# An attention and expert block on one core: h_lo moved to GpSimd, a third chunk of lag, weight splits in pieces

## The chip, the cores and the metric

One NeuronCore of a Trainium2 chip runs the whole program. The metric is the time of one execution on the device in microseconds (us). Five engines work side by side and meet at semaphores: TensorE (PE, whose weight loads are listed as PEld), VectorE (DVE), ScalarE (ACT), GpSimd (POOL) and SyncE (SP), which issues the DMAs.

## The reference

The input has 8 rows of 512 tokens with 128 features. The program first does a block of attention with 16 heads between two norms. Then comes the part that the change touches: every token goes through all eight experts.

```python
x = x + _layernorm(attention(_layernorm(x)))
xn = _layernorm(x)
g = einsum('bsh,ehf->ebsf', xn, w_gate)          # 8 experts, 128 -> 512
u = einsum('bsh,ehf->ebsf', xn, w_up)
h = silu(g) * u
expert_out = einsum('ebsf,efh->ebsh', h, w_down) # 512 -> 128
cw = router_probs * gate_weights                 # two softmaxes over the experts
cw = cw / (sum(cw) + 1e-9)
x = x + _layernorm(einsum('ebsh,bse->bsh', expert_out, cw))
```

## The kernel before

The attention stage ends at about 376 us; its last row's closing work (the norm after attention, the second norm, the router and the gates) is carried into the expert stage and done there in small steps, one per chunk, next to the first expert.

The expert stage is the function `experts`. A **unit** is one row of 512 tokens in one expert: 64 units, in the order expert 0 rows 0 to 7, expert 1 rows 0 to 7, and so on. Tokens lie along the free dimension. A unit has four **chunks** j, each 128 of the 512 hidden features. Each product is made of three matmuls in the format fp32r: operands are split into a high and a low part (hi and lo), and hi by hi, lo by hi and hi by lo are summed in PSUM. A chunk is therefore nine matmuls of 512 columns: three for gate, three for up (`up`, L1208), three for down (`down`, L1222).

What one chunk passes through:

- TensorE fills a gate and an up bank (two of each, in turn).
- ScalarE takes silu of gate (`silu`, L1272) into `act_g`.
- VectorE multiplies it with up (`times`, L1340): h.
- ScalarE copies h to the rounded `h_hi` (`high`, L1279), always after the silu of the next chunk.
- VectorE subtracts, `h_lo = h - h_hi` (`low`, L1347), after the product of the next chunk.
- TensorE does the down matmuls two chunks behind the up matmuls; the third of them reads `h_lo`.

After the fourth chunk VectorE weighs the down bank with the token's gate (`weigh`, L1361, weights in `cwb`, loaded by DMA for one expert at a time) into the single buffer `term`, and GpSimd adds it to `acc` (`add`, L1434). In the last expert that sum goes to `fin` instead (L1432).

Weights are double buffered. SP loads the raw weights of the expert after next; once per expert, in unit 0, ScalarE rounds all 1536 columns (`w_hi`, L1300) and GpSimd subtracts (`w_lo`, L1466) for the next expert. TensorE waits for `w_split` at the start of an expert.

In the last expert each finished row goes through a norm: TensorE transposes `fin` back (`rows`, L1254), ScalarE copies the bank to `row` (L1307), VectorE takes statistics (L1371 to L1385) and a first guess of the reciprocal root (L56), GpSimd does three Newton steps of four operations on 128x4 numbers and a shift (`newton`, L1442 to L1450), ScalarE normalises (L1315), GpSimd adds the residual (L1456), and SP stores the row.

Every engine runs its instructions in the order in which they are written. `walk` (L1105) writes that order: the first expert is unrolled, the middle six run in loops of two units, the last expert is unrolled for three units and looped for the rest.

Of the kernel before, what the change touches and what calls it, by code (L numbers as in the profile page):

```python
# [44 lines left out]
FIN_STEPS = 4  # L45
NEWTON_WAITS = 4 * NEWTON_STEPS
# [992 lines left out]
def experts(nc, B, T, C, E, F, NT, FT, NTOK, sem, keep, x_all, xn2_hi, xn2_lo, ident, w_hi, w_lo,  # L1039
# [3 lines left out]
    M, last_row, cw_stored, xn2_split = tail  # L1043

# [3 lines left out]
    with ExitStack() as ctx:  # L1048
# [9 lines left out]
        R = M[0]  # L1058
        cwb = sb("cwb", [P, 2, NTOK])
        acc = sb("acc", [P, NU + 1, T])  # L1060
        act_g = sb("act_g", [P, 2, T])
        h = sb("h", [P, FT, T])
        h_hi = sb("h_hi", [P, FT, T], F32R)
        h_lo = sb("h_lo", [P, FT, T], F32R)
        term = sb("term", [P, T])
        fin = sb("fin", [P, T])
        row = sb("row", [P, 2, NT, C])
        rown = sb("rown", [P, NT, C])
        res = sb("res", [P, NT, C])
# [5 lines left out]
        nhvar = sb("nhvar", [P, 2, NT])  # L1075
        nmean = sb("nmean", [P, 2, NT])
        nshift = sb("nshift", [P, 2, NT])
        three_halves = sb("three_halves", [P, NT])
# [8 lines left out]
        guess_ready = sem("guess_ready")  # L1087
# [5 lines left out]
        fin_ready = sem("fin_ready")  # L1093
        rows_ready = sem("rows_ready")
        row_copied = sem("row_copied")

        res_ready = sem("res_ready")
        zeroed = sem("zeroed")

        res_free = sem("res_free")  # L1100
        vec = Progress(sem("vec_steps2"))
        pool = Progress(sem("pool_steps2"))
        out_view = out.rearrange("b (j p) c -> p b j c", p=P)

        def walk(eng, start, unit, finish):  # L1105

            def units(e, par, peeled):  # L1110

                for t in range(peeled):
                    unit(e, par, t, t % 2)
                if peeled == NU:
                    return
                with eng.Fori(0, (NU - peeled) // 2) as k:
                    unit(e, par, k * 2 + peeled, 1)
# [12 lines left out]
            finish()  # L1130
# [18 lines left out]
        def before_unit(step, e, t, *args):  # L1149

            step(e - 1, NU - 1, FT - 1, *args) if isinstance(t, int) and t == 0 else step(e, t - 1, FT - 1, *args)
# [9 lines left out]
        def _(sp):  # L1161
            def start(e, par):
# [15 lines left out]
                sp.wait_ge(w_split, e)  # L1178
# [9 lines left out]
            with sp.Fori(0, NU) as f:  # L1188
                sp.wait_ge(res_ready, f + 2)
                sp.dma_start(out_view[:, bass.ds(f, 1)].rearrange("p b j c -> p (b j) c"),  # L1190
                             res[:]).then_inc(res_free, 16)
            sp.wait_ge(res_free, 16 + 16 * NU)

        @block.tensor
        def _(pe):
# [30 lines left out]
            def start(e, par):  # L1226
                pe.wait_ge(w_split, e + 1)

            def unit(e, par, t, d):
                if is_first_expert(e) and t == NU - 1:  # L1230
                    pe.wait_ge(xn2_split, B + 1)
                for j in range(FT):
# [4 lines left out]
                    if j == 1 and is_last(e) and known(t, 2):  # L1237
                        rows(t - 2)
                    if j >= 2:
                        down(e, par, t, d, j - 2)  # L1240
                    elif not is_first(e, t):

                        if isinstance(t, int) and t == 0:
                            down(e - 1, 1 - par, NU - 1, 1, j + 2)
                        else:
                            down(e, par, t - 1, 1 - d, j + 2)

            def rows(f):

                pe.wait_ge(fin_ready, f + 1)  # L1250
                if known(f, 1):
                    pe.wait_ge(row_copied, f)
                for j in range(NT):
                    mm = pe.transpose(R[:, j * P:(j + 1) * P], fin[:, j * P:(j + 1) * P], ident[:])  # L1254
                mm.then_inc(rows_ready, 1)

            def finish():
                down(E - 1, 1, NU - 1, 1, 2)
                down(E - 1, 1, NU - 1, 1, 3)
                rows(NU - 2)  # L1260
# [5 lines left out]
        def _(act):  # L1266
# [7 lines left out]
            def high(e, t, j):  # L1274
                n = chunk(e, t, j)
                act.wait_ge(h_done, n + 1)
                if known(n, FT):
                    act.wait_ge(down_done, n - FT + 1)
                act.activation(h_hi[:, j], h[:, j], ACT.Copy).then_inc(hi_done, 1)  # L1279

            def unit(e, par, t, d):
                for j in range(FT):
                    silu(e, t, j)
                    if j >= 1:
                        high(e, t, j - 1)
                    elif not is_first(e, t):
                        before_unit(high, e, t)
# [3 lines left out]
                    if j == 2 and is_last(e) and known(t, 2):  # L1291
                        copy_rows(t - 2, d)
                    if j >= 2 and is_last(e) and known(t, 3):
                        normalise(t - 3, 1 - d, j - 2)
                    if j == FT - 1 and isinstance(t, int) and t == 0 and not is_last(e):

                        if known(e, 1):
                            act.wait_ge(down_done, chunk(e, 0, 0))
                        act.wait_ge(w_loaded[1 - par], 24 * (e + par) + 48)
                        act.activation(w_hi[:, 1 - par], raw_w[:, 1 - par], ACT.Copy).then_inc(w_hi_done, 1)  # L1300
# [4 lines left out]
            def copy_rows(f, d):  # L1305
                act.wait_ge(rows_ready, f + 1)
                act.activation(row[:, d].rearrange("p j c -> p (j c)"), R[:], ACT.Copy).then_inc(row_copied, 1)  # L1307

            def normalise(f, d, half):

                if half == 0:
                    act.wait_ge(rstd_ready, f + 1)
                    act.wait_ge(res_ready, f + 1)
                for j in range(2 * half, 2 * half + 2):
                    ins = act.activation(rown[:, j], row[:, d, j], ACT.Identity, bias=nshift[:, d, j:j + 1],  # L1315
                                         scale=rstd[:, d].bitcast(F32)[:, j:j + 1])
# [3 lines left out]
            def finish():  # L1320
                high(E - 1, NU - 1, FT - 1)
                for f, d in ((NU - 2, 0), (NU - 1, 1)):
                    if f == NU - 2:
                        normalise(f - 1, 1, 0)
                        copy_rows(f, d)
                        normalise(f - 1, 1, 1)
                    else:
                        copy_rows(f, d)
                    normalise(f, d, 0)
                    normalise(f, d, 1)  # L1330
# [4 lines left out]
        def _(ve):  # L1335
            def times(e, t, j):
                n = chunk(e, t, j)
                ve.wait_ge(silu_done, n + 1)

                ve.tensor_tensor(h[:, j], act_g[:, j % 2], U[j % 2][:], ALU.mult).then_inc(h_done, 1)  # L1340

            def low(e, t, j):
                n = chunk(e, t, j)
                ve.wait_ge(hi_done, n + 1)
                if known(n, FT):
                    ve.wait_ge(down_done, n - FT + 1)
                ve.tensor_tensor(h_lo[:, j], h[:, j], h_hi[:, j].bitcast(F32), ALU.subtract).then_inc(lo_done, 1)  # L1347

            def weigh(e, par, t, d):

                u = e * NU + t
                first_rows = isinstance(e, int) and e == 0 and isinstance(t, int) and t < NU - 1
# [3 lines left out]
                if is_last(e) and known(t, 1):  # L1356
                    ve.wait_ge(fin_ready, t)
                elif known(u, 1):
                    ve.wait_ge(acc_done, u)
                cws = cwb[:, par, bass.ds(t * T, T)]  # L1360
                ve.tensor_tensor(term[:], D[d][:], cws, ALU.mult).then_inc(term_done, 1)  # L1361
# [4 lines left out]
            def stats_of(f, d):  # L1366

                vec.start(f * FIN_STEPS)
                ve.wait_ge(row_copied, f + 1)
# [164 lines left out]
```

## Time and profile before

| | |
|---|---|
| median of 3 runs | 1003.42 us (1002.17 to 1004.25) |
| profiled execution, its span | 1003.0 us |
| TensorE busy (matmuls, ends modelled) | 893.7 us, 89% |
| VectorE / ScalarE / GpSimd busy | 711.2 / 613.4 / 235.1 us |
| mean granted TensorE clock | 0.962 |
| DMA | 28.15 MB, 28 GB/s over the span |

Busy time is a union of durations, and the durations of matmuls overlap: a matmul of 512 columns is shown with about 0.40 us while the next starts 0.23 us after it. A number in square brackets at the end of a row of the timeline is the engine's idle time just before it and what ended that. The expert stage covers the slices from the 16th of 40 on.

### The profile page before, as it was taken

The numbers are of one execution on the slowest core, as the hardware profiler recorded it, in microseconds if no ns is written. First come the engines' busy times: TensorE is split into PE (matmuls) and PEld (weight loads), VectorE is DVE, ScalarE is ACT, GpSimd is POOL, SyncE is SP. The second block draws the span as 40 slices with busy tenths as digits, with TensorE's granted clock in tenths as the row PEclk, the third lists the DMA queues.
The fourth block names the chain that finished last, engine by engine and source line by source line (L and its number), as shares of the span: only waits on it lengthen the run. The fifth ranks groups of instructions, "written<-read, shape, count | busy, mean of one in ns | idle before, by whom it ended". The sixth has DMA issues, their size and how long they took to land. (4 is left out here: it accounts for less than half of the span.)

```text
span 1003.0 us, 16663 instructions
## 1 busy us (share of the span) xinstructions
PE 893.7 (89%) x4803; PEld 563.1 (56%) x4803; DVE 711.2 (71%) x1624; ACT 613.4 (61%) x945; POOL 235.1 (23%) x294
## 2 busy tenths in 40 slices
PE   2499899999989988898899999999999999999990
PEld 1224333343333326676677777777777777777760
DVE  7765867869677564786677777677777677777882
ACT  2298988979889884354455555455454555555662
POOL 7233030220303003111211212112112112111665
PEclk9599999999999999899899999999999999999995
DMA  5000000000000004501410410401602402300001
GB/s 162 1 1 1 1 0 0 0 0 0 0 0 0 1 4 72 77 1 34 95 41 1 76 40 9 88 18 19 96 0 30 85 0 39 44 0 1 22 21 42
DMA packets 49103, 28.15 MB, mean 28 GB/s; under 512 B 1328, under 2 KB 47024, under 8 KB 49072
## 3 DMA queue, kind: packets, MB, share of 16 engines
q1 hardware_dynamic: 49072, 27.77, 14.5%
q8 instruction: 15, 0.25, 0.1%
q14 instruction: 16, 0.13, 0.0%
HBM read 25.54 MB, written 2.23 MB: 28 GB/s over the span
## 5 line engine op out<-in xcount | busy, mean ns | idle before, releaser
L1272 ACT ACTIVATE act_g<-gate 128x512 f32<-128x512 f32 x256 | 152.9, 597 | 281.4 <-PE up L1208 281.2
L1340 DVE TENSOR_TENSOR h<-act_g,up 128x512 f32<-128x512 f32 x256 | 175.7, 686 | 157.9 <-ACT act_g L1272 157.5
L522 ACT ACTIVATE probs<-scores 128x1024 f32<-128x1024 f32 x256 | 252.4, 1029 | 45.7 <-PE scores L375 44.0
L1347 DVE TENSOR_TENSOR h_lo<-h,h_hi 128x512 fp32r<-128x512 f32 x256 | 218.5, 853 | 0.0
L1434 POOL TENSOR_TENSOR acc<-acc,term 128x512 f32 (+1 forms) x56 | 72.5, 1294 | 417.8 <-DVE term L1361 417.8
L1279 ACT ACTIVATE h_hi<-h 128x512 fp32r<-128x512 f32 x256 | 160.0, 625 | 3.2 <-DVE h L1340 3.2
L389 PE MATMUL pv<-probs,V 128*32 128x512 f32 x1024 | 137.6, 610 | 0.0
L1222 PE MATMUL down<-h_lo,w_hi 128*128 128x512 f32 x256 | 108.9, 425 | 23.0 <-DVE h_lo L1347 22.3
L375 PE MATMUL scores<-QK 64*128 64x512 bf16 x512 | 100.2, 389 | 11.1 <-ACT probs L522 8.7
L375 PEld LDWEIGHTS scores<-QK 64*128 64x128 bf16 x512 | 25.0, 92 | 150.4 <-ACT probs L522 92.0
L1222 PE MATMUL down<-h_hi,w_hi 128*128 128x512 f32 x256 | 104.2, 407 | 3.8 <-ACT h_hi L1279 3.8
L1208 PE MATMUL gate<-xn_hi,w_hi 128*128 (+1 forms) x256 | 103.5, 404 | 1.3 <-PEq L145 1.0
L1208 PE MATMUL gate<-xn_hi,w_lo 128*128 (+1 forms) x256 | 102.7, 401 | 0.0
L1222 PE MATMUL down<-h_hi,w_lo 128*128 128x512 f32 x256 | 102.7, 401 | 0.0
L1208 PE MATMUL gate<-xn_lo,w_hi 128*128 (+1 forms) x256 | 102.0, 399 | 0.0
L1208 PE MATMUL up<-xn_hi,w_lo 128*128 (+1 forms) x256 | 101.9, 398 | 0.0
L1208 PE MATMUL up<-xn_hi,w_hi 128*128 (+1 forms) x256 | 101.6, 397 | 0.0
L1208 PE MATMUL up<-xn_lo,w_hi 128*128 (+1 forms) x256 | 101.4, 396 | 0.0
L1222 PEld LDWEIGHTS down<-h_lo,w_hi 128*128 128x128 f32 x256 | 49.0, 191 | 57.8 <-DVE h_lo L1347 48.1
L610 POOL TENSOR_TENSOR rot_a<-qkv,rope_g 128x256 f32<-128x256 f32 x32 | 27.1, 847 | 223.7 <-ACT qkv L514 223.6
L413 PE MATMUL side<-ident_bf,stack 128*128 128x128 bf16 x512 | 39.7, 226 | 27.6 <-DVE stack L786 25.5
L1208 PEld LDWEIGHTS gate<-xn_hi,w_hi 128*128 128x128 f32 x256 | 49.0, 191 | 18.8 <-issue 10.8
(126 smaller groups left out, 1139.0 us busy)
## 6 DMA issues: line engine op xcount, KB each, us to landing
cwb<-expert_weights SPq DMA_DIRECT2D x6, 2048.0 KB, 29.4
cwb<-expert_weights SPq DMA_DIRECT2D x2, 1792.0 KB, 35.5
x_all<-in_x SPq DMA_DIRECT2D x8, 256.0 KB, 4.1
raw_w<-in_w_gate SPq DMA_DIRECT2D x8, 256.0 KB, 28.1
raw_w<-in_w_up SPq DMA_DIRECT2D x8, 256.0 KB, 11.4
raw_w<-in_w_down SPq DMA_DIRECT2D x8, 256.0 KB, 10.1
out<-res SPq DMA_DIRECT2D x8, 256.0 KB, 2.3
cwb<-expert_weights SPq DMA_DIRECT2D x2, 256.0 KB, 7.4
```

Source lines behind the costliest of these rows:

```text
L375: mm = pe.matmul(S[half % 2][:, a * T:(a + 1) * T], QK[rows, pair, 1, i * P:(i + 1) * P], QK[rows, pair, 0, :], start=True, stop=True)
L389: mm = pe.matmul(O[g % 2][VCOLS * j:VCOLS * (j + 1), :], V[:, i, 4 * g + j, :], probs[:, n % 2, j * T:(j + 1) * T], start=(i == 0), stop=( ...
L413: mm = pe.transpose(bf[:, s, j * P:(j + 1) * P], src, ident_bf[:])
L522: act.activation(probs[:, n % 2, c * 2 * T:(c + 1) * 2 * T], S[half % 2][:], ACT.Exp, bias=1.0, scale=SCALE).then_inc(probs_ready, 1)
L610: gp.tensor_tensor(rot_a[:, j].rearrange("p (h d) -> p h d", d=HD), qk.rearrange("p (h d) -> p h d", d=HD), cos, ALU.mult)
L1208: mm = pe.matmul(bank[j % 2][:], w[:, par, k, cols], xs[part], start=(m == 0), stop=(m == 2))
L1222: mm = pe.matmul(D[d][:], w[:, par, 2, cols], part[:, j], start=(j == 0 and m == 0), stop=(j == FT - 1 and m == 2))
L1272: act.activation(act_g[:, j % 2], G[j % 2][:], ACT.Silu).then_inc(silu_done, 1)
L1279: act.activation(h_hi[:, j], h[:, j], ACT.Copy).then_inc(hi_done, 1)
L1340: ve.tensor_tensor(h[:, j], act_g[:, j % 2], U[j % 2][:], ALU.mult).then_inc(h_done, 1)
L1347: ve.tensor_tensor(h_lo[:, j], h[:, j], h_hi[:, j].bitcast(F32), ALU.subtract).then_inc(lo_done, 1)
L1434: gp.tensor_tensor(a, a, term[:], ALU.add).then_inc(acc_done, 1)
```

## The change

- `LAG = 3`: the down matmuls run three chunks behind the up matmuls.
- `low` moves from VectorE to GpSimd. `times` on VectorE waits for it before it overwrites h.
- The weight split runs in three pieces of 512 columns, at the end of units 2, 4 and 6 of an expert. `w_split` counts pieces.
- `weigh` moves from chunk 2 to chunk 3 of the next unit. In the first expert rows 0 to 5 are weighed straight into `acc`; only rows 6 and 7 of `acc` are cleared before. `add` runs two units behind.
- In the last expert `fin`, the transposed bank, `rown` and `res` are double; statistics and normalise read the PSUM bank (no copy to `row`); the Newton steps run on VectorE, all ten operations behind the product of chunk 2.
- The last expert is unrolled whole; in the other loops two units are peeled in place of one at each end.

```diff
+    LAG = 3
+    HB = FT
+    PIECES = 3
+    FINAL_STEPS = 4 + 3 * NEWTON_STEPS
+    DIRECT = NU - 2
-        R = M[0]
+        R = M
@@ walk
-                    unit(e, par, t, t % 2)
+                    unit(e, par, t, t % 2, t // 2 - 1 if t in (2, 4, 6) else None)
-                    unit(e, par, k * 2 + peeled, 1)
-                    unit(e, par, k * 2 + peeled + 1, 0)
-                unit(e, par, NU - 1, 1)
+                    unit(e, par, k * 2 + peeled, 0, k)
+                    unit(e, par, k * 2 + peeled + 1, 1, None)
-                    units(pair * 2 + step, step % 2, 1)
+                    units(pair * 2 + step, step % 2, 2)
-            units(E - 1, 1, 3)
+            units(E - 1, 1, NU)
@@ SP, start
-                sp.wait_ge(w_split, e)
+                sp.wait_ge(w_split, PIECES * (e - 1) + 1)
@@ TensorE
-                pe.wait_ge(w_split, e + 1)
+                pe.wait_ge(w_split, PIECES * e + 1)
-                    if j == 1 and is_last(e) and known(t, 2):
+                    if j == 3 and is_last(e) and t >= 2:
                         rows(t - 2)
-                    if j >= 2:
-                        down(e, par, t, d, j - 2)
+                    if j >= LAG:
+                        down(e, par, t, d, j - LAG)
...
@@ ScalarE, unit
+                    if is_last(e) and t >= 4 and j < 2:
+                        normalise(t - 4, j)
+                    if j == FT - 1 and piece is not None and not is_last(e):
+                        split_high(e, par, piece)
...
@@ VectorE
             def times(e, t, j):
                 n = chunk(e, t, j)
                 ve.wait_ge(silu_done, n + 1)
+                if known(n, FT):
+                    ve.wait_ge(lo_done, n - FT + 1)
+            def final_steps(f):
+                vec.start(f * FINAL_STEPS)
+                ve.wait_ge(rows_ready, f + 1)
+                for j in range(NT):
+                    ins = ve.bn_stats(stats[:, j], R[f % 2][:, j * P:(j + 1) * P])
+                vec.did(ins)
+                yield
...
+                vec.did(rsqrt_guess(ve, rstd[:, f % 2], var[:]))
+                yield
+                y = rstd[:, f % 2].bitcast(F32)
+                for k in range(NEWTON_STEPS):
+                    vec.wait(ve)
+                    vec.did(ve.tensor_tensor(newt[:], y, y, ALU.mult))
+                    vec.wait(ve)
+                    vec.did(ve.scalar_tensor_tensor(newt[:], newt[:], -0.5, var[:], ALU.mult, ALU.mult))
+                    vec.wait(ve)
+                    vec.did(ve.scalar_tensor_tensor(y, newt[:], 1.5, y, ALU.add, ALU.mult))
+                vec.wait(ve)
+                ve.scalar_tensor_tensor(nshift[:, f % 2], mv[:, :, 0], -1.0, y, ALU.mult,
+                                        ALU.mult).then_inc(rstd_ready, 1)
+                yield
+            def unit(e, par, t, d, piece):
+                steps = final_steps(t - 3) if is_last(e) and t >= 3 else iter(())
                 for j in range(FT):
                     times(e, t, j)
-                    if j >= 1:
-                        low(e, t, j - 1)
-                    if j == 2 and not is_first(e, t):
+                    if j == FT - 1 and not is_first(e, t):
...
                     if is_first_expert(e):
                         next(last_steps, None)
+                    next(steps, None)
@@ GpSimd
+            def unit(e, par, t, d, piece):
+                for j in range(FT):
+                    if j == 0:
+                        if not is_first_expert(e):
+                            if isinstance(t, int) and t < 2:
+                                add(e - 1, NU - 2 + t)
+                            else:
+                                add(e, t - 2)
+                        if not is_first(e, t):
+                            before_unit(low, e, t, d)
+                    else:
+                        low(e, t, d, j - 1)
+                    if j == 2 and is_last(e) and t >= 4:
+                        residual(t - 4)
+                if piece is not None and not is_last(e):
+                    split_low(e, par, piece)
             def finish():
+                add(E - 1, NU - 2)
+                low(E - 1, NU - 1, 1, FT - 1)
+                residual(NU - 4)
                 add(E - 1, NU - 1)
+                for f in range(NU - 3, NU):
+                    residual(f)
```

## Rows read from the trace of the kernel before

**Rows 1.** Page part 1: busy time, share of the span, instructions.

```profile
PE 893.7 (89%) x4803; PEld 563.1 (56%) x4803; DVE 711.2 (71%) x1624; ACT 613.4 (61%) x945; POOL 235.1 (23%) x294
```

**Rows 2.** Timeline (start, us, what [idle before]) of a regular unit of expert 4.

```profile
701.70 0.40 PE L1208 MATMUL gate<-xn_hi,w_hi 128*128 x1
...
705.98 0.69 DVE L1340 TENSOR_TENSOR h<-act_g,up 128x512 f32<-128x512 f32 x1 [0.17 <-ACT act_g L1272]
706.00 1.30 POOL L1434 TENSOR_TENSOR acc<-acc,term 128x512 f32 x1 [5.25 <-DVE term L1361]
...
706.59 1.26 DVE L1347 TENSOR_TENSOR h_lo<-h,h_hi 128x512 fp32r<-128x512 f32 x1
...
707.47 0.40 PE L1222 MATMUL down<-h_hi,w_lo 128*128 128x512 f32 x1
707.91 0.19 PEld L1222 LDWEIGHTS down<-h_lo,w_hi 128*128 128x128 f32 x1 [0.48 <-DVE h_lo L1347]
```

**Rows 3.** Timeline of PE: first matmuls of chunk 9, units 8, 56.

```profile
405.76 0.63 PE L1208 MATMUL gate<-xn_hi,w_hi 128*128 128x512 f32 x1
...
466.80 0.63 PE L1208 MATMUL gate<-xn_hi,w_hi 128*128 128x512 f32 x1
...
901.97 0.39 PE L1208 MATMUL gate<-xn_hi,w_hi 128*128 128x512 f32 x1
```

**Rows 4.** Timeline around the weight split of expert 4.

```profile
697.28 3.48 POOL L1466 TENSOR_TENSOR w_lo<-raw_w,w_hi 128x1536 fp32r<-128x1536 f32 x1 [0.73 <-ACT w_hi L1300]
698.32 2.98 DVE L1347 TENSOR_TENSOR h_lo<-h,h_hi 128x512 fp32r<-128x512 f32 x1
...
701.36 0.50 PE L1222 MATMUL down<-h_lo,w_hi 128*128 128x512 f32 x1 [1.85 <-DVE h_lo L1347]
```

**Rows 5.** Waits over the span: who for whom, us, times, longest.

```profile
PEld down L1222 <- DVE h_lo L1347: 48.1, 67, 4.1
...
PEld gate L1208 <- issue: 10.8, 23, 2.7
```

**Rows 6.** Timeline in the last units and at the end.

```profile
965.14 0.86 DVE L1371 BATCH_NORM_STATS2 stats<-row 128x6 f32<-128x128 f32 x4
...
973.86 0.68 DVE L1361 TENSOR_TENSOR term<-down,cwb 128x512 f32<-128x512 f32 x1
...
998.92 1.26 POOL L1456 TENSOR_TENSOR res<-x_all,rown 128x512 f32<-128x512 f32 x1 [1.76 <-ACT rown L1315]
```

**Rows 7.** Page part 5: groups by line; busy, mean ns of one.

```profile
L1272 ACT ACTIVATE act_g<-gate 128x512 f32<-128x512 f32 x256 | 152.9, 597 | 281.4 <-PE up L1208 281.2
...
L1279 ACT ACTIVATE h_hi<-h 128x512 fp32r<-128x512 f32 x256 | 160.0, 625 | 3.2 <-DVE h L1340 3.2
```

**Rows 8.** Timeline in the first expert.

```profile
402.52 0.69 DVE L1361 TENSOR_TENSOR term<-down,cwb 128x512 f32<-128x512 f32 x1 [4.62 <-DMA cwb<-expert_weights]
...
417.70 0.50 PE L1222 MATMUL down<-h_lo,w_hi 128*128 128x512 f32 x1 [1.20 <-DVE h_lo L1347]
...
437.37 0.16 DVE L664 SCALAR_TENSOR_TENSOR newt<-newt,var 128x4 f32<-128x4 f32 x1
...
460.27 0.50 PE L1222 MATMUL down<-h_hi,w_hi 128*128 128x512 f32 x1 [1.11 <-ACT h_hi L1279]
...
465.54 0.28 PE L447 MATMUL side<-ident,cw 128*32 128x128 f32 x1 [2.61 <-DVE cw L899]
```

**Rows 9.** Timeline early in the span, where GpSimd works without a pause.

```profile
25.29 0.72 POOL L618 TENSOR_TENSOR rot_a<-rot_a,rot_b 128x256 f32<-128x256 f32 x1
25.40 0.77 DVE L664 SCALAR_TENSOR_TENSOR msq_t<-msq_t,msq 128x132 f32<-128x132 f32 x1
25.98 3.47 POOL L645 TENSOR_TENSOR w_lo<-raw_w,w_hi 128x1536 fp32r<-128x1536 f32 x1
26.20 3.39 DVE L666 SCALAR_TENSOR_TENSOR msq_r<-msq_t,msq_r 128x132 f32<-128x132 f32 x1
...
29.96 0.29 DVE L664 SCALAR_TENSOR_TENSOR msq_t<-msq_t,msq 128x132 f32<-128x132 f32 x1
```

More of the change, by code:

```diff
@@ L1147, in known, with before_unit @@
             return not isinstance(n, int) or n >= least
-        def before_unit(step, e, t, *args):
-            step(e - 1, NU - 1, FT - 1, *args) if isinstance(t, int) and t == 0 else step(e, t - 1, FT - 1, *args)
+        def before_unit(step, e, t, d, *args):
+            if isinstance(t, int) and t == 0:
+                step(e - 1, NU - 1, 1, FT - 1, *args)
+            else:
+                step(e, t - 1, 1 - d, FT - 1, *args)
         def gate_rows(e, rows=slice(0, NTOK // P)):
@@ L1187, in _ @@
                 start(pair * 2 + 2, 0)
[L1188 to L1192, printed above, removed]
+            for f in range(NU):
+                sp.wait_ge(res_ready, f + 1)
+                sp.dma_start(out_view[:, f], res[:, f % 2]).then_inc(res_free[f % 2], 16)
+            for d in range(2):
+                sp.wait_ge(res_free[d], 16 * NU // 2)
         @block.tensor
@@ new lines, in unit, with split_high @@
+                    if j == FT - 1 and piece is not None and not is_last(e):
+                        split_high(e, par, piece)
+            def split_high(e, par, piece):
+                if known(e, 1):
+                    act.wait_ge(down_done, chunk(e, 0, 0))
+                act.wait_ge(w_loaded[1 - par], 24 * (e + par) + 48)
+                act.activation(w_hi[:, 1 - par, bass.ds(piece, 1)].rearrange("p k f -> p (k f)"),
+                               raw_w[:, 1 - par, bass.ds(piece, 1)].rearrange("p k f -> p (k f)"),
+                               ACT.Copy).then_inc(w_hi_done, 1)
@@ L1302, in start, with normalise @@
             def start(e, par):
                 pass
[L1305 to L1309, printed above, removed]
+            def normalise(f, half):
                 if half == 0:
                     act.wait_ge(rstd_ready, f + 1)
-                    act.wait_ge(res_ready, f + 1)
+                    if f >= 2:
+                        act.wait_ge(res_ready, f - 1)
@@ L1320, in finish @@
             def finish():
[L1321 to L1330, printed above, removed]
+                high(E - 1, NU - 1, 1, FT - 1)
+                for f in range(NU - 4, NU):
+                    normalise(f, 0)
+                    normalise(f, 1)
             walk(act, start, unit, finish)
@@ L1422, in _, with low @@
         def _(gp):
+            def low(e, t, d, j):
+                n = chunk(e, t, j)
+                gp.wait_ge(hi_done, n + 1)
+                if known(n, HB):
+                    gp.wait_ge(down_done, n - HB + 1)
+                gp.tensor_tensor(h_lo[:, j], h[:, j], h_hi[:, j].bitcast(F32),
+                                 ALU.subtract).then_inc(lo_done, 1)
             def add(e, t):
@@ L1428, in add @@
                 if is_last(e):
[L1430 to L1432 removed]
+                    if t >= 2:
+                        gp.wait_ge(rows_ready, t - 1)
+                    gp.tensor_tensor(fin[:, t % 2], a, term[:], ALU.add).then_inc(acc_done, 1)
                 else:
                     gp.tensor_tensor(a, a, term[:], ALU.add).then_inc(acc_done, 1)
[L1436 to L1451 removed]
@@ L1454, in residual @@
                 gp.wait_ge(normed, f + 1)
[L1455 to L1473 removed]
+                if f >= 2:
+                    gp.wait_ge(res_free[f % 2], f // 2 * 16)
@@ new lines, in residual, with unit @@
+                gp.tensor_tensor(res[:, f % 2], x_all[:, f], rown[:, f % 2], ALU.add).then_inc(res_ready, 1)
+            def unit(e, par, t, d, piece):
+                for j in range(FT):
[3 more added lines that the diff above has]
+                                add(e - 1, NU - 2 + t)
+                            else:
+                                add(e, t - 2)
+                        if not is_first(e, t):
+                            before_unit(low, e, t, d)
+                    else:
+                        low(e, t, d, j - 1)
[3 more added lines that the diff above has]
+                    split_low(e, par, piece)
```

165 lines of the change are left out of this document (43 added, 122 removed).

## The prediction

> **What bounds the kernel now.** I read the busy shares first, then the start times of the units, then one regular unit in order of time, then the waits, then the end. A unit is one row of 512 tokens in one expert, four chunks j of 9 matmuls; units are numbered 0 to 63, eight to an expert, chunks 0 to 255. TensorE is the engine nearest to full [rows 1], and a matmul's duration there overlaps the next one's, so I count starts: from 701.70 to 707.47 there are 25 steps, 0.2308 us each, 2.077 a chunk and 8.31 a unit [rows 2]. The 48 units of experts 1 to 6 take 435.2 us (466.80 to 901.97 [rows 3]), 9.07 each: 0.76 a unit, 36 us in all, is not matmul work. What it is shows in the same unit: GpSimd's acc add (1.30) and VectorE's h_lo (1.26 in place of the usual 0.69) overlap, h_lo ends 0.55 after the add, so it did nothing while the add ran, and TensorE's third down matmul, at 707.91 in place of 707.70, comes 0.21 late. Once per expert the same happens with the 3.48 us weight split: h_lo 2.98, TensorE idle 1.85 [rows 4]. The product h, which reads one operand from PSUM, ran beside the same add in 0.69 [rows 2]; so two SBUF operands on VectorE and a GpSimd operation exclude each other, one PSUM operand does not. The waits agree: h_lo is the first cause on the weight loads of down [rows 5].
>
> The profiled execution spans 1003.0 us, 0.4 below the median of the runs; I sum in the span and add 0.4. Its parts: 466.8 up to unit 8 (attention, first expert), 435.2, 72.6 from unit 56 to the end of the weighing of unit 62 (974.54), and a tail of 28.5 [rows 3, 6].
>
> **h_lo on GpSimd, three chunks of lag (experts 1 to 6).** VectorE keeps only h and the weighing, both with a PSUM operand, so the exclusion has nothing left to act on. GpSimd's h_lo has the shape of the add: 1.30. Per unit 4 + 1 of them, 6.5 of 8.31; with a weight piece (a third of 3.48, with the fixed part 1.3) 7.8, in three of eight units. After the end of a chunk's up matmuls: silu 0.60, and high comes behind the next chunk's silu, so at 2.08 + 0.5 + 0.63 = 3.2 [rows 7]; h_lo until 4.5, or 5.1 behind an add. TensorE reads h_lo three chunks later, 6.23 + 0.46 = 6.7 (with two chunks it would be 4.6, no room). In a unit after a split piece, piece and add stand ahead of the last chunk's low: 10.05, 11.35, 12.7 against a need at 12.9. That fits, barely; I put 0.1 on each of 18 such units, 1.8 (bounds 0 and 1.3 each). ScalarE's piece (a third of its split, about 0.5) lies in a slot with 0.8 free. The loop edges stay: 22 of the 23 idle stretches before a gate load cost 8.1 together [rows 5], part of it the usual gap between loads; I take 5.0 (bounds 0 and 8.1). The half clock after the first expert's last wait (the gate matmul at 466.80 lasts 0.63, not 0.40 [rows 2, 3]) stays too, 8 matmuls by 0.2 = 1.6. Sum 48 x 8.31 + 1.8 + 5.0 + 1.6 = 407.2: **28.0 less** (bounds 35 and 5).
>
> SP's loads of the next weights now wait for the third piece of an earlier expert, done a unit before SP gets there; the late load that stalled expert 1 has two units more. Nothing queues there. Two added waits are covered: the product h waits for the low of four chunks before (done at 4.5 to 6.3 after that chunk's up, the product comes at 8.9), and the weighing at the end of a unit for an add at its start; behind either stands only the next h.
>
> **The first expert.** Two things. The weighing waited 4.62 for its weights, until 402.52, and held the h behind it; TensorE went on with chunk 9 at 405.76 [rows 3, 8]. The load is untouched. Weighing now stands one chunk later, so it holds chunk 8's h, done at 402.52 + 0.69 + 0.69 = 403.9, and TensorE goes on with chunk 10: 3.8 gained, no more. Then three waits like that at 417.70 (1.0 to 1.2, plus 0.1 of restart) go: 4.2. Against it, the last row's norms and gates on VectorE (small steps, 0.16 when free [rows 8], 0.20 with the wait between two of them) now meet an h_lo on GpSimd in 1.30 of every 2.08. Three small steps fit into the 0.78 that is left; the slots with four or more operations (apply of the first norm, second norm, its apply) don't, and the h behind them comes late by 1.0, 0.3 and 1.5; the gate steps, for which TensorE waited 2.61, come 1.7 later, and the wait of 1.11 at 460.27 [rows 8], for a high held up by ScalarE's loading of tables, is taken up by the third chunk but for 0.1. Net **4.5 less** (bounds 11 less, 5 more).
>
> **The last expert.** The ten Newton steps of each row move from GpSimd (hidden there) into one slot of VectorE, all with SBUF operands. The nearest rows for that: with GpSimd operations back to back, each step on VectorE ran once per GpSimd operation, 0.77 beside one of 0.72 and 3.39 beside one of 3.47, where a free one took 0.29 [rows 9]; the next GpSimd operation gets in between two dependent steps. GpSimd has six operations a unit here (four h_lo, add, residual). VectorE in order, from h of chunk 0 at 0: h, statistics (0.86 [rows 6]), h, 0.5 of aggregation to 2.7; var and guess, each behind one h_lo, to 4.3; h to 5.0; Newton: one step behind the third h_lo (5.65), one behind the residual (7.2), one behind the fourth (8.7), then GpSimd has nothing until the next h, seven steps to 10.3; h, weighing: 11.7. TensorE needs that h two chunks on and idles 2.6. Some of it comes back at half clock, so up to 12.3 a unit for units 60 to 63; unit 59, without a residual, 10.5; units 56 to 58 8.31 each and 0.5 of transposes; 2.1 until the first h: 24.9 + 0.5 + 2.1 + 10.5 + 4 x 11.8 = 85.2 with 11.8 (12.3 would add 2; I keep 11.8): **12.6 more** than 72.6. From both sides: if nothing collides, 8 x 8.31 + 2 + 2.1 = 70.6; if GpSimd and VectorE ran wholly in turn, 7.85 + 7.25 = 15.1 a unit, 99.
>
> **The tail,** from the weighing of unit 62: row 5's steps end at 6.45 (behind add, h_lo and residual), last weighing 7.15, add 8.5, row 6's steps 12.3, row 7's 17.45 (its Newton starts behind residual 6, at 15.4), normalise 1.75, residual 1.3, store 2.8 as now (1003.0 less 1000.18 [rows 6]): 23.4, **5.1 less**. The row copies go and 13 steps of GpSimd become 10 of VectorE; bounds 9 less and 0.
>
> Statistics and normalise now read PSUM instead of a copy in SBUF. By rows this is free: h with a PSUM operand takes 0.69, as h_lo without one. 
>
> Sum: 1003.0 - 28.0 - 4.5 + 12.6 - 5.1 = 978.0, with 0.4 978.4: **978**.
>
> **Rivals.** (1) The exclusion doesn't bite in the last expert, because Newton's steps slip between GpSimd's. For it: GpSimd is idle in 0.8 of 2.08; against: the rows at 25.40 and 26.20. Then 70.6 in place of 85.2: 964. (2) h_lo comes late after split pieces: the slack there is 0.2. If ScalarE's piece or GpSimd's issue costs 0.07 per operation more than counted over two units, 18 to 21 units stall about 1.0: 998. Against: one piece per two units, time to recover. (3) GpSimd and VectorE run wholly in turn in the last expert (99) and the first expert gains nothing: 978.4 + 13.8 + 4.5 = 997. (4) Slower: GpSimd paces the stream. Its place is each unit of the first seven experts, 5.375 operations on average with 0.07 of issue each; it decides when that passes 8.43, from 1.50 us an operation, and makes the kernel slower from 1.58 (0.45 x 56 = 25). At 1.7: 1.08 x 56 = 60, 1039. The adds beside VectorE work took 1.30, so an h_lo would have to be costlier than the add. (5) The waits for h_lo were covered anyway and the change does nothing for them: excluded by starts, since TensorE's own steps show the gaps.
>
> **How the numbers follow.** Forecast 0.57 (own range 966 to 988); rival 1 0.20; rival 2 0.10; rival 3 0.08; rival 4 0.05. Below 956 three terms would have to reach their best end at once, 0.04; above 995 lie half of rival 2, half of rival 3 and rival 4, 0.14. Range 956 to 995. A change under 0.2% (2 us) can't be told from none by the runs of this kernel; rivals 2 and 3 reach into it for 0.02 and past it for 0.01. Faster 0.92, same 0.02, slower 0.06.
>
> **What would show it.** Units of experts 1 to 6 at 8.3 to 8.5 with no wait on h_lo, and none in the unit after a piece (else rival 2); GpSimd's h_lo at 1.30; in the first expert VectorE's small operations stretched to about 1.3; in the last expert var, guess and three Newton steps of a row stretched so, seven at 0.16, and TensorE idle 2 to 3 us a unit behind h; a tail of 23 us. Units 60 to 63 at 8.8 would make the forecast wrong by 12; units of the middle experts above 8.8 would make it wrong on the other side.

## The result and the profile after

The changed kernel takes 966.66 us, median of four runs (965.76 to 968.25), against 1003.4 (1002.17 to 1004.25): ratio 0.9637, 95% interval 0.962 to 0.9655. The profiled execution spans 963.7 us. The four parts of the prediction's sum, in the span:

| part | before | forecast | measured |
|---|---|---|---|
| start to unit 8 | 466.8 | 462.3 | 458.3 |
| 48 units of experts 1 to 6 | 435.2 | 407.2 | 401.3 |
| unit 56 to the end of the weighing of unit 62 | 72.6 | 85.2 | 82.6 |
| tail | 28.5 | 23.4 | 21.5 |

The time is 11.7 below the forecast of 978.4, and all four parts came out below theirs, so no miss in one part hid behind a miss in another.

The page of the changed kernel, parts 1 and 5 (columns as in [rows 1, 7]):

```profile
PE 873.4 (91%) x4803; PEld 565.2 (59%) x4803; DVE 553.4 (57%) x1432; ACT 612.0 (64%) x951; POOL 524.5 (54%) x451
...
L1420 POOL TENSOR_TENSOR h_lo<-h,h_hi 128x512 fp32r<-128x512 f32 x256 | 329.5, 1294 | 124.1 <-ACT h_hi L1274 121.8
L1333 DVE TENSOR_TENSOR h<-act_g,up 128x512 f32<-128x512 f32 x256 | 175.6, 686 | 288.1 <-ACT act_g L1267 287.7
```

GpSimd went from 235 to 525 us busy, VectorE from 711 to 553. An h_lo costs 1.294 on GpSimd, the price assumed from the add. TensorE's first gate matmuls of units 8 and 56, which answer to [rows 3], and its waits, which answer to [rows 5]:

```profile
458.32 0.40 PE L1202 MATMUL gate<-xn_hi,w_hi 128*128 128x512 f32 x1
...
859.58 0.39 PE L1202 MATMUL gate<-xn_hi,w_hi 128*128 128x512 f32 x1
```

```profile
PEld gate L1202 <- issue: 11.7, 5, 2.7
...
PE gate L1202 <- DVE h L1333: 10.8, 8, 1.9
...
PEld down L1216 <- POOL h_lo L1420: 3.2, 13, 1.1
```

The wait of down on h_lo fell from 48.1 us to 3.2: twelve weight loads of 0.17 to 0.18 in units behind a piece, covered by the matmuls ahead of them (such units take 8.29 to 8.32), and one of 1.12 in the tail. The waits before gate at a loop's edge went too: of the 5 that are left none lies in experts 1 to 6. The new late one is h, eight times, four of them in the last expert and four in the first. One unit of the last expert shows how; VectorE first, then GpSimd:

```profile
910.57 0.37 DVE L1367 BATCH_NORM_AGGREGATE mv<-stats 128x2 f32<-128x6 f32 x4
910.98 1.02 DVE L1370 TENSOR_SCALAR var<-mv 128x4 f32<-128x4 f32 x1
912.04 0.17 DVE L54 TENSOR_SCALAR rstd<-var 128x4 int32<-128x4 int32 x1
912.12 0.69 DVE L1333 TENSOR_TENSOR h<-act_g,up 128x512 f32<-128x512 f32 x1
912.72 1.13 DVE L1377 TENSOR_TENSOR newt<-rstd 128x4 f32<-128x4 f32 x1
913.88 1.23 DVE L1379 SCALAR_TENSOR_TENSOR newt<-newt,var 128x4 f32<-128x4 f32 x1
915.14 1.21 DVE L1381 SCALAR_TENSOR_TENSOR rstd<-newt,rstd 128x4 f32<-128x4 f32 x1
916.39 0.16 DVE L1377 TENSOR_TENSOR newt<-rstd 128x4 f32<-128x4 f32 x1
...
917.65 0.69 DVE L1333 TENSOR_TENSOR h<-act_g,up 128x512 f32<-128x512 f32 x1
```

```profile
909.42 2.56 POOL L1420 TENSOR_TENSOR h_lo<-h,h_hi 128x512 fp32r<-128x512 f32 x2
912.54 1.29 POOL L1420 TENSOR_TENSOR h_lo<-h,h_hi 128x512 fp32r<-128x512 f32 x1 [0.57 <-ACT h_hi L1274]
913.79 1.30 POOL L1447 TENSOR_TENSOR res<-x_all,rown 128x512 f32<-128x512 f32 x1
915.04 1.30 POOL L1420 TENSOR_TENSOR h_lo<-h,h_hi 128x512 fp32r<-128x512 f32 x1
```

Three Newton steps end one by one with GpSimd's h_lo, residual and h_lo; then GpSimd has nothing to do, and seven steps run at 0.16 each. The h behind them is late, and TensorE stood still:

```profile
918.48 0.47 PE L1202 MATMUL gate<-xn_hi,w_hi 128*128 128x512 f32 x1 [1.87 <-DVE h L1333]
```

### The profile page after: what moved, and what is told of

It reads as the page before. It is cut to its first block, busy times and chain, and to the rows that moved or that the text cites. A ratio compares the mean times of both kernels' runs of the same rounds, so it can differ in the third digit from the quotient of the medians.

```text
span 963.7 us, 16909 instructions
## 1 busy us (share of the span) xinstructions
PE 873.4 (91%) x4803; PEld 565.2 (59%) x4803; DVE 553.4 (57%) x1432; ACT 612.0 (64%) x951; POOL 524.5 (54%) x451
## 4 chain that ended last, share of the span: by engine, by line
PE 47%; issue 5%; POOL 3%; DMA 3%; DVE 2%; ACT 1%; POOLq 0%; DVEq 0%; ACTq 0%
PE down L1216 16%; PE gate L1202 16%; PE up L1202 15%; DMA cwb<-expert_weights 3%; POOL h_lo L1420 2%; POOL res L1447 1%; DVE h L1333 1%; POOL fin L1431 0%; ACT act_g L1267 0%; DVE xn L700 0%; DVE newt L660 0%; DVE rstd L664 0%; DVE acc L1348 0%; POOLq L1051 0%; ACT L1267 0%
## 5 line engine op out<-in xcount | busy, mean ns | idle before, releaser
L1420 POOL TENSOR_TENSOR h_lo<-h,h_hi 128x512 fp32r<-128x512 f32 x256 | 329.5, 1294 | 124.1 <-ACT h_hi L1274 121.8
L1202 PE MATMUL gate<-xn_hi,w_hi 128*128 (+1 forms) x256 | 101.9, 398 | 11.8 <-DVE h L1333 10.8
L1216 PE MATMUL down<-h_lo,w_hi 128*128 128x512 f32 x256 | 102.6, 401 | 0.7 <-POOL h_lo L1420 0.7
L1433 POOL TENSOR_TENSOR acc<-acc,term 128x512 f32 (+1 forms) x50 | 64.8, 1295 | 0.0
L1202 PEld LDWEIGHTS gate<-xn_hi,w_hi 128*128 128x128 f32 x256 | 48.6, 190 | 27.3 <-issue 11.7
```

The source lines that it names most:

```text
L1202: mm = pe.matmul(bank[j % 2][:], w[:, par, k, cols], xs[part], start=(m == 0), stop=(m == 2))
L1216: mm = pe.matmul(D[d][:], w[:, par, 2, cols], part[:, j], start=(j == 0 and m == 0), stop=(j == FT - 1 and m == 2))
L1420: gp.tensor_tensor(h_lo[:, j], h[:, j], h_hi[:, j].bitcast(F32), ALU.subtract).then_inc(lo_done, 1)
L1433: gp.tensor_tensor(a, a, term[:], ALU.add).then_inc(acc_done, 1)
```

## The experiments

The theory: TensorE's wait on h_lo is gone because h_lo left VectorE and a third chunk covers its slower place; the last expert pays for Newton's steps beside GpSimd's work. The rivals: the lag alone, or the move alone, gives the gain; the pieces are needed, or not; the last expert is long for another reason. Code is shown in part, `...` marks what is left out; except for the last two, each time is a single run. The kernel before took 1002.9 to 1004.0 us on the same chips.

**Two chunks of lag.**

```diff
-    LAG = 3
+    LAG = 2
...
```

> The changed kernel with two chunks of lag in place of three; everything else stays, h_lo on GpSimd too. Theory (the third chunk is needed because h_lo on GpSimd is slower than the need): h_lo ends 4.5 us after its chunk's up matmuls, 5.1 or more when the add of GpSimd stands ahead of it, and TensorE would now read it at 4.6. So about one wait of 0.5 to 0.8 on h_lo a unit, more after a split piece: units of experts 1 to 6 at 8.8 to 9.1 in place of 8.36, their 48 units 422 to 437 us in place of 401.3, the run 985 to 1005. Rival (moving h_lo off VectorE is what pays, the lag is spare): 48 units within 3 us of 401.3, the run 967 to 970.

Measured: 1042.97 us, 48 units in 470.6, slower than the kernel before. TensorE's waits in this kernel:

```profile
PEld down L1216 <- POOL h_lo L1419: 94.9, 151, 1.7
PE down L1216 <- POOL h_lo L1419: 28.8, 33, 1.3
```

The move without the lag is a loss, and that rival is out. Both forecasts (the 48 units and the run) were too low: h_lo is late in most chunks, 151 times in all, and not once a unit; units take 9.2, and 10.5 to 10.95 around a piece. One chunk of the changed kernel shows why:

```profile
663.03 0.39 PE L1202 MATMUL up<-xn_lo,w_hi 128*128 128x512 f32 x1
...
666.81 1.29 POOL L1420 TENSOR_TENSOR h_lo<-h,h_hi 128x512 fp32r<-128x512 f32 x1 [0.78 <-ACT h_hi L1274]
...
669.95 0.40 PE L1216 MATMUL down<-h_lo,w_hi 128*128 128x512 f32 x1
```

Without an add ahead of it, h_lo ends at 668.10, 4.7 after the up matmuls and not 4.5. TensorE reads it at 669.95; one chunk earlier it would read it at 667.88, before it is there.

**h_lo back on VectorE, three chunks of lag.**

```diff
...
@@ VectorE, unit
                     times(e, t, j)
+                    if j >= 1:
+                        low(e, t, d, j - 1)
+                    elif not is_first(e, t):
+                        before_unit(low, e, t, d)
@@ GpSimd, unit
-                            before_unit(low, e, t, d)
-                    else:
-                        low(e, t, d, j - 1)
...
```

> The changed kernel with h_lo back on VectorE, behind the product of the next chunk; three chunks of lag, split pieces and the Newton steps on VectorE stay. Theory A (the exclusion between VectorE and GpSimd is harmless once TensorE reads h_lo a chunk later: before, h_lo was 0.2 us late behind an add, the third chunk gives 2.08): 48 units of experts 1 to 6 at 400 to 403 us, no wait of TensorE on h_lo, VectorE's h_lo at 1.26 beside the adds all the same. Theory B (h_lo has to leave VectorE, since blocked h_lo also hold up the next product): 48 units at 415 to 435. First expert: the last row's small steps no longer meet an h_lo on GpSimd, so by either theory unit 8 starts 2 to 5 us before 458.3. Last expert: VectorE carries 4 h, 4 h_lo, weigh, statistics, aggregation and 13 small steps, about 10 us a unit, so units 60 to 63 stay at 10 to 11. The run 960 to 966 by A, 975 to 995 by B.

Measured: 954.19 us, 12 below the changed kernel and below the 960 to 966 that I gave theory A; 48 units in 398.1, each at 8.29 to 8.31, and no wait on h_lo in them. So the move was not what gained. GpSimd and VectorE of this kernel, one add and the h_lo beside it, and the group of h_lo:

```profile
716.00 1.30 POOL L1437 TENSOR_TENSOR acc<-acc,term 128x512 f32 x1
```

```profile
716.37 1.47 DVE L1340 TENSOR_TENSOR h_lo<-h,h_hi 128x512 fp32r<-128x512 f32 x1
```

```profile
L1340 DVE TENSOR_TENSOR h_lo<-h,h_hi 128x512 fp32r<-128x512 f32 x256 | 206.6, 807 | 0.2 <-issue 0.2
```

The exclusion still bites: 57 of the 256 h_lo take 0.95 to 1.61 in place of 0.68. In the 48 units TensorE waits for none of them, because it reads them a chunk later (the one wait on h_lo, 2.03, is for the very last one, in the tail). The first expert took 78.6 us (unit 0 to unit 8) against 81.2, the last stretch 76.9 against 82.6: with h_lo off GpSimd, VectorE's small steps are held less often.

**No Newton steps.** The three Newton steps, nine operations, are left out, and the shift follows the guess.

> The changed kernel without the nine operations of the three Newton steps of the last norm (the guess of the reciprocal root is used as it is). Theory (the Newton steps on VectorE, three of them held to 1.2 us each behind GpSimd's h_lo and residual, are what stretches the last expert): each row loses about 4.6 us of VectorE time, units 60 to 63 fall from 9.9 to 12.5 to about 8.8, the stretch from the start of unit 56 to the end of the weighing of unit 62 from 82.6 to 71 to 74, the tail of 21.5 by 3 to 5; the run 951 to 955. Rival (the last expert is long because GpSimd has six operations a unit, or because of the transposes): that stretch stays above 78, the run 960 to 963.

Measured: 947.55 us, below the 951 to 955 expected. The last stretch took 70.0 in place of 82.6, the tail 16.8 in place of 21.5, units 58 to 62 8.72 to 8.75 each. The Newton steps cost 12.6 in the stream and 4.7 behind it; the transposes cost 0.45 a unit (58 and 59 against 8.29 for 56 and 57), and the sixth GpSimd operation from unit 60 on, the residual, costs nothing.

**The split in one piece.**

```diff
-    PIECES = 3
+    PIECES = 1
-                    unit(e, par, t, t % 2, t // 2 - 1 if t in (2, 4, 6) else None)
+                    unit(e, par, t, t % 2, 0 if t == (2 if is_first_expert(e) else 1) else None)
...
```

> The changed kernel with the weight split in one piece of 1536 columns at the end of unit 1 (unit 2 in the first expert), everything else as it is. Theory (a piece is short enough to pass within the third chunk's slack, the whole is not): GpSimd's split takes 3.5 us, the add and the last chunk's h_lo stand behind it, so that h_lo ends about 2 us later than TensorE reads it; one wait of about 2 us per expert in seven experts, with some half clock behind it: 15 to 25 us more, the run 982 to 992, of it 13 to 21 in experts 1 to 6. Rival (the third chunk takes the whole split as well, the pieces buy nothing): 966 to 969.

The piece is now all 1536 columns, at the end of unit 1 (unit 2 in the first expert).

Measured: 981.11 us, 48 units in 416.8 (15.5 more). TensorE of this kernel, the second of six such rows in experts 1 to 6, and the GpSimd work ahead of it:

```profile
556.86 0.50 PE L1216 MATMUL down<-h_lo,w_hi 128*128 128x512 f32 x1 [1.89 <-POOL h_lo L1420]
```

```profile
550.82 3.52 POOL L1438 TENSOR_TENSOR w_lo<-raw_w,w_hi 128x1536 fp32r<-128x1536 f32 x1
554.30 1.28 POOL L1433 TENSOR_TENSOR acc<-acc,term 128x512 f32 x1
555.53 3.77 POOL L1420 TENSOR_TENSOR h_lo<-h,h_hi 128x512 fp32r<-128x512 f32 x3
```

As expected in experts 1 to 6, with the run just under the 982 to 992: h_lo behind split and add, TensorE idle for 1.89 to 1.96 in each. With h_lo on GpSimd the pieces are needed.

**The kernel before with the lag alone.** Its `down` runs three chunks behind, and `weigh` moves to chunk 3.

```diff
-                    if j >= 2:
-                        down(e, par, t, d, j - 2)
+                    if j >= 3:
+                        down(e, par, t, d, j - 3)
...
-                    if j == 2 and not is_first(e, t):
+                    if j == FT - 1 and not is_first(e, t):
...
```

> The kernel before with one part of the change alone: three chunks of lag (and the weighing one chunk later, which follows from it). h_lo stays on VectorE, the weight split in one piece in unit 0, the Newton steps on GpSimd. Theory A (the third chunk alone gives the gain, since it covers h_lo's lateness of 0.2 behind an add and 2.3 behind a split): experts 1 to 6 take 398 plus 5 to 8 for the late weight load of expert 1, which stays, plus 0 to 0.5 for each split: 404 to 409 us in place of 435.2; last expert (unit 56 to the end of the weighing of unit 62) 69 to 72; the run 960 to 970. Theory B (the gain needs the move of h_lo or the pieces as well): experts 1 to 6 above 418, the run above 978.

Measured: 975.03 us. The 48 units took 406.7, as expected: 28.5 of the change's 33.9 there come from the lag alone, and of the 8.6 above the 398.1 of h_lo on VectorE with pieces 5.5 are one unit of expert 1, whose split waits for a late weight load (ScalarE waited 4.54 for it). The first expert, too, gained by the lag alone: 78.7 from unit 0 to unit 8, where the kernel before took 89.1 and the changed kernel 81.2 (1.3 of the 2.5 between the last two are a shorter wait for the DMA of the gate weights). The last expert was a miss, and with it the run: 82.1 where I expected 69 to 72. TensorE and VectorE of this kernel in unit 60:

```profile
902.24 0.66 PE L1254 MATMUL side<-ident,fin 128*128 128x128 f32 x4 [0.94 <-POOL fin L1433]
...
904.33 0.47 PE L1208 MATMUL gate<-xn_hi,w_hi 128*128 x1 [0.74 <-DVE h L1341]
```

```profile
901.04 1.17 DVE L1383 TENSOR_SCALAR var<-mv 128x4 f32<-128x4 f32 x1
902.24 1.20 DVE L1385 TENSOR_SCALAR nhvar<-var 128x4 f32<-128x4 f32 x1
```

With the weighing a chunk later, `fin` comes too late for transposes at chunk 1, and the norm's steps fall on GpSimd's sum and residual, ahead of the next h. By these rows the later transposes of the change (chunk 3) belong to its lag; no run moves the transposes alone.

**The split in one piece, h_lo on VectorE.** The two edits above together.

> The kernel with h_lo on VectorE and three chunks of lag (954.2), its weight split in one piece of 1536 columns at the end of unit 1 (unit 2 in the first expert). Theory (the pieces are only needed because h_lo queues behind the split on GpSimd; on VectorE it is held to about 3.0 us, 2.3 late, against 2.8 of slack): no wait on h_lo, experts 1 to 6 at 398 to 402, the run 952 to 957. Rival (the whole split stalls TensorE wherever h_lo runs, as it did with h_lo on GpSimd: 1.96 per expert and half clock behind it): experts 1 to 6 at 408 to 417, the run 964 to 972.

Measured: 960.54 us, 48 units in 402.6. Nearer to the theory, but outside its time: one unit per expert at 9.03 to 9.05 in place of 8.29. TensorE waits twice there, first for h_lo and then for the next h:

```profile
478.09 2.94 DVE L1340 TENSOR_TENSOR h_lo<-h,h_hi 128x512 fp32r<-128x512 f32 x1
...
480.95 0.68 DVE L1333 TENSOR_TENSOR h<-act_g,up 128x512 f32<-128x512 f32 x1
481.08 0.19 PEld L1216 LDWEIGHTS down<-h_lo,w_hi 128*128 128x128 f32 x1 [0.49 <-DVE h_lo L1340]
...
481.77 0.47 PE L1202 MATMUL gate<-xn_hi,w_hi 128*128 x1 [0.19 <-DVE h L1333]
```

The held h_lo (2.94) ends at 481.03, and the down matmul, in its turn at 480.87, comes 0.21 late: the slack was 0.2 too small. The h behind it has two banks of slack, not three chunks, which I had left out; gate comes 0.46 late by it. In the first expert the wait for h was 2.16.

**Newton of rows 0 to 4 back on GpSimd,** with h_lo on VectorE. Rows 5 to 7, behind the stream, stay on VectorE.

```diff
...
@@ VectorE, final_steps
+                if in_stream:
+                    vec.did(ve.tensor_scalar(nhvar[:, f % 2], var[:], -0.5, None, ALU.mult))
+                    ve.tensor_scalar(nmean[:, f % 2], mv[:, :, 0], -1.0, None, ALU.mult)
+                    rsqrt_guess(ve, rstd[:, f % 2], var[:]).then_inc(guess_ready, 1)
...
+                    yield
+                    return
...
@@ GpSimd, unit
+                    if j == 3 and is_last(e) and t >= 3:
+                        newton(t - 3)
...
```

> The kernel with h_lo on VectorE and three chunks of lag (954.2), and in the last expert the Newton steps of rows 0 to 4 back on GpSimd; rows 5 to 7, behind the stream, stay on VectorE; the last weighing stands ahead of row 5's Newton steps, and the last down ahead of row 6's transposes. Theory (Newton on VectorE is what is left of the last expert's loss): VectorE has 7 to 8 us of work a unit, units 60 to 63 fall from 8.9 to 10.2 to 8.75, the wait of 2.0 on the last h_lo goes, the run 945 to 950. Rival (13 small GpSimd operations of 0.20 each hold h_lo on VectorE as the Newton steps did): units 60 to 63 stay above 9.3, the run 951 to 955.

Measured: 948.52 us; units 58 to 61 at 8.74 to 8.75 and unit 62 at 8.88, the last stretch 71.9. As expected. Of the 5.7 gained, the last stretch gave 5.0, the tail took back 1.6 (22.5 in place of 20.9), and 2.4 came ahead of unit 8, where this edit changes no step: in the first expert TensorE idled 0.51 behind the DMA of the gate weights, and 3.11 in the run compared.

**The first row's gate weights by themselves,** on top of that.

```diff
+                    sp.dma_start(cwb[:, 0].rearrange("p (q t) -> p q t", t=P)[:, slice(0, NT)],
+                                 gate_rows(0, slice(0, NT))).then_inc(cw_first, 16)
...
```

> As the kernel with Newton back on GpSimd, and the gate weights of the first row loaded by a DMA of their own ahead of the other rows. Theory (the first weighing waits for one DMA of 28 blocks of 128 tokens though it needs 4 of them, and TensorE idles 1.8 to 3.2 behind it): that wait goes, unit 2 falls from 12 to 13 to about 9.5, the run 3 to 5 us below the one without it. Rival (the wait moves to the second weighing, which needs the rest): no change, within 1 us.

Measured: 946.09 us, 2.4 less; unit 2 fell from 9.10 to 8.37. Only these 0.7 are the edit's: 1.4 lie in unit 0 (10.88 and 9.46), which runs ahead of that wait. The gain is below the 3 to 5 expected, since in the run compared TensorE idled only 0.51 there (0.5 to 3.7 over all runs that load the rows together). The first two weighings no longer wait for a DMA:

```profile
397.31 0.68 DVE L1374 TENSOR_TENSOR acc<-down,cwb 128x512 f32<-128x512 f32 x1
406.84 0.69 DVE L1374 TENSOR_TENSOR acc<-down,cwb 128x512 f32<-128x512 f32 x1
```

**Both timed.**

> The kernel with h_lo back on VectorE and three chunks of lag, timed in three rounds: 953 to 956 us, ratio to the kernel before 0.950 to 0.953, below the changed kernel's 0.9637 with no overlap of the intervals. If the one look was an outlier: above 0.958.

> The same with Newton of rows 0 to 4 back on GpSimd and the first row's gate weights in a DMA of their own, timed in three rounds: 945 to 948 us, ratio 0.941 to 0.945, 6 to 10 us below the one with h_lo on VectorE alone. If the gain of the DMA was the spread of single runs: 948 to 950.

Measured: 954.7 us (954.25 to 956.26), ratio 0.9511, interval 0.9496 to 0.9527, as expected; and 949.81 us (948.0 to 951.86), ratio 0.9465, interval 0.9444 to 0.9486, 4.9 below it and not 6 to 10. It lies in the range that I gave to the DMA's gain being mere spread (948 to 950), but the trace says otherwise: unit 2 took 8.31, with no wait. Both beat the changed kernel, and none of the three intervals meets another. Why the last one came out 3.7 above its single run is in the last section.

The middle units on one table (48 units, us):

| | two chunks | three chunks | three, split whole at unit 1 |
|---|---|---|---|
| h_lo on VectorE | 435.2 (split whole at unit 0) | 398.1 | 402.6 |
| h_lo on GpSimd | 470.6 | 401.3 | 416.8 |

The kernel of the 398.1 took 401.9 in the profile of the four runs, at a slower pace of TensorE (last section), so 398.1 and 401.3 are not told apart by this table.

## Why the prediction was right, and where its reason was not

**Experts 1 to 6.** The size held, the reason half. I wrote that with h_lo gone from VectorE "the exclusion has nothing left to act on". The runs show in its place that the third chunk does the work: with h_lo on VectorE the exclusion goes on in 57 h_lo and costs nothing, and with h_lo on GpSimd and two chunks the kernel is slower than before. The move is no gain at all; it made the pieces more needed and cost time in the first and last expert (954.7 without it, 966.66 with it, four runs each). What I had right was that the two go together in this change ("with two chunks it would be 4.6, no room"). The 5.9 beyond the forecast are two terms that did not come, 5.0 for the loop edges and 1.8 for the units after a piece; part of that was taken back by 18 units at a slower pace (8.36 to 8.37 in place of 8.29, last section). The loop edges stalled TensorE because nothing else was queued; the lag alone took them away (units at 8.29 in the kernel before with three chunks), so they were cover lost, not a price of the loop. The slack of 0.2 behind a piece was enough: such a unit lost 0.03 at most. Left over is unit 8 at 9.90, 1.6 above a regular one, as forecast, by a stretch at half clock (granted clock 0.50 from 458.9 to 461.8).

**The first expert,** 8.5 in place of 4.5. The DMA wait stayed and held one chunk less, as worked out: these rows answer to [rows 8].

```profile
401.75 0.69 DVE L1348 TENSOR_TENSOR acc<-down,cwb 128x512 f32<-128x512 f32 x1 [4.79 <-DMA cwb<-expert_weights]
```

```profile
403.18 0.47 PE L1202 MATMUL gate<-xn_hi,w_hi 128*128 128x512 f32 x1 [1.80 <-DVE h L1333]
...
457.44 0.28 PE L445 MATMUL side<-ident,cw 128*32 128x128 f32 x1 [2.06 <-DVE cw L897]
```

The price of the small steps failed in one term. They were stretched to 1.2 where I said (412.30: 1.21 beside an h_lo of GpSimd), and TensorE waited 0.90, 0.93 and 0.74 for an h, 2.6 against the 2.8 forecast. But the wait for the gate steps, which I put at 1.7 more than the 2.61 before, became 0.55 shorter: once TensorE stands still, no new h reaches GpSimd, which did nothing from 456.00 to 457.38, and the last steps ran free. In the kernel before, one of them had been held while TensorE waited, by the acc add at 463.76, which I had not read; in the changed kernel that add comes later (458.66):

```profile
463.81 1.24 DVE L893 TENSOR_SCALAR cws<-cws 128x4 f32<-128x4 f32 x1
```

In the changed kernel the exclusion held these steps while the stream ran and not once it stood. I had also left out a wait of 1.70 in unit 1, for an h_lo held by the first expert's weight split; it went with the lag and the pieces (unit 1 fell from 11.61 to 9.66):

```profile
394.06 0.51 PE L1222 MATMUL down<-h_lo,w_hi 128*128 128x512 f32 x1 [1.70 <-DVE h_lo L1347]
```

Against these, the three waits like that at 417.70 come to 3.7 and not to the 4.2 that I wrote. Of the 8.5, 0.6 lie ahead of unit 0 and are not the change's; and the DMA wait alone, whose idle time on TensorE ran from 0.5 to 3.7 in runs that load alike, moves this part by more than the term that failed.

**The last expert,** 10.0 more in place of 12.6. The order of events was as forecast, three steps held and seven at 0.16, h late. Two sizes were off: the guess (0.17 at 912.04) slipped into a gap of 0.57 on GpSimd, and TensorE idled 1.87 and not 2.6. And each stall fell a unit later than I had put it: unit 59 took 8.75 where I had 10.5, units 60 and 61 took 9.86 and 10.86 where I had 11.8, and unit 62 took 12.45. Rival 1 (Newton slips between) is out by 12 us, by the run without Newton. What I did not weigh is that h_lo on VectorE and Newton on GpSimd, as before, would take 71.9 here.

**The tail,** 21.5 against 23.4, the same chain; row 7's steps ended 15.9 behind the weighing of unit 62 in place of 17.45, since residual 6 held one of its Newton steps (1.18 at 955.12) and not their start. The last residual (998.92 in [rows 6]) in the changed kernel:

```profile
959.70 1.26 POOL L1447 TENSOR_TENSOR res<-x_all,rown 128x512 f32<-128x512 f32 x1 [3.40 <-ACT rown L1310]
```

VectorE's steps set it: without Newton it is 16.8. The statistics from PSUM took 0.88 there (942.13), against 0.86 from the copy in SBUF [rows 6], so leaving PSUM out of the sum was right.

**Rivals 2 to 4.** Rival 2 named the right place: with the whole split TensorE idles up to 1.96 for h_lo. With pieces of 1.3 it never came to that. Rival 3 is out: the last stretch took 82.6, not 99, and the first expert gained. GpSimd pacing (rival 4) did not come either: 1.294 an operation, far from 1.58.

## What to carry to other kernels

When a result is late for its reader by a few tenths, first move the reader: another step of lag gave 28.5 us in the 48 middle units by itself, while moving the producer to a slower engine gave nothing more and put that engine into everybody's way. When two engines exclude each other, count what each short step of the one will meet on the other, above all in stages where both are busy; dependent steps pay for each operation of the other engine anew. And after adding lag, look for the steps that had been placed by the old distance: here the transposes of the last expert, where the lag alone cost 9.5 us.

## What the runs showed of the hardware

**What is held beside GpSimd.** In the tail of the changed kernel VectorE works beside GpSimd's sum and residual, which run from 948.73 to 951.22:

```profile
948.73 1.26 POOL L1431 TENSOR_TENSOR fin<-acc,term 128x512 f32<-128x512 f32 x1 [2.70 <-DVE term L1348]
949.95 1.27 POOL L1447 TENSOR_TENSOR res<-x_all,rown 128x512 f32<-128x512 f32 x1
```

```profile
949.55 0.37 DVE L1367 BATCH_NORM_AGGREGATE mv<-stats 128x2 f32<-128x6 f32 x4
949.95 1.28 DVE L1370 TENSOR_SCALAR var<-mv 128x4 f32<-128x4 f32 x1
951.27 0.17 DVE L54 TENSOR_SCALAR rstd<-var 128x4 int32<-128x4 int32 x1
```

The aggregation runs free (0.37 as always), the add of a constant to 128x4 numbers is held for 1.28, though it has one operand in SBUF; my rule of two operands was too narrow. The Trainium skill (SBUF — State Buffer: Who interferes with whom) says it so: two SBUF inputs meet a GpSimd instruction that reads SBUF, and tensor_scalar can take the shared ports by its two-port mode. The trace agrees, and shows scalar_tensor_tensor held as well (1.21 to 1.23 against 0.16).

**Two paces of TensorE at the full clock.** In the profile of the best version's four runs the matmuls come every 0.2326 us, in that of its single run every 0.2304. Stretches of 60 us of the one and the other (length, then busy us of PE, PEld, DVE, ACT and POOL, count in brackets, then granted clock, DMA share, GB/s):

```profile
700.00:760.00 60.00, 60.00 (x259) 48.40 (x258) 44.49 (x65) 33.22 (x60) 11.58 (x9) 1.00 0.24 44
```

```profile
700.00:760.00 60.00, 60.00 (x262) 48.91 (x261) 45.25 (x66) 33.80 (x62) 11.99 (x10) 1.00 0.27 48
```

The granted clock is 1.00 in both, without a wait in either, and 48 units take 401.9 and 398.1 us. In the kernel with one split both paces occur in one execution (units of 8.37 in expert 1, 8.29 in expert 4), and so they do in the changed kernel (8.37 in unit 16, 8.29 in unit 32). What switches it is open. In the kernels with three chunks, whose middle units TensorE sets, it is 3.8 us over 48 units, so differences under 4 us between such kernels need several runs.

**Half clock after a wait** can't be foretold from the idle time in these traces. In the changed kernel the matmuls ran on at the full clock of 2.4 GHz (granted clock 1.00) after 1.87 us of idle time at 907.63 and 1.85 at 930.90. After the same 1.87 at 918.48 they fell, four matmuls later, to the lower level of 1.2 GHz (granted clock 0.50 from 919.9 to 922.4, 0.63 each), and that unit took 12.45 where its neighbour took 10.86. In the kernel with one split two of the six waits of 1.89 to 1.96 were followed by such a stretch (units of 11.4 in place of 10.5).
